# Tile 1's convolution by channel groups on 32x32 parts of TensorE, tile 0's left dense

## The chip, the cores and the metric

The kernel runs on all 8 cores of one Trainium2 chip. Each core takes 8 of the 64 batches and does the same work on them; the cores exchange nothing. The metric is the device time of the slowest core in microseconds (us), median over the runs. In one core TensorE (PE) multiplies, VectorE (DVE), ScalarE (ACT) and GpSimd (POOL) work on elements, and transfers are issued by SyncE (SP) and by ACT on queues of their own.

## What is computed

x has the shape (64, 32, 512): batch, channel (or token), feature. The reference, cut to its spine:

```
h  = sum over k of softmax(mlp(cond))[b, k] * weight[k] @ x[b] + bias        # channel mixing, 32 x 32 for each batch
q, k, v = h Wq, (h Wc) Wk, (h Wc) Wv;  q, k rotated;  a = softmax(q k^T / 4) v Wo   # 32 heads of 16
x1 = x + a
y  = conv1d(x1, weight (32, 8, 9), padding 4, 4 groups) + cond @ c_weight^T + bias  # along the 512 features
z  = y W^T + b + 2 * sum over e of softmax(y Wr)[e] * (y A[e]^T) Bm[e]^T     # 4 experts, rank 8
out = x1 + z
```

The convolution has 9 taps along the feature axis and 4 groups: each of 8 output channels reads only the 8 input channels of its own group.

## The kernel before

**Tiles.** A core's 8 batches are two tiles (T = 2) of four batches: 4 x 32 = 128 rows, one for each (batch, channel). The program is written engine by engine, and the order of calls at the end of each engine's block is the order in which that engine works; semaphores tie the engines together. `mm` stands for a multiplication's handle, `then_inc` raises a semaphore, `wait_ge` waits for one. In `pe.matmul(out, a, b)` the operand a is held in the array (the weight load, PEld) and b is streamed through it.

**Precision.** Multiplications of plain f32 show in the profile as two instructions each; f32r ones (the _hi and _lo parts, where a number is split in a rounded part and its rest) as one. So the profile has x12 where the program has 6 f32 multiplications.

**Phases.** The 512 features are held as NP = 4 phases of M = 128: feature 4m + p stands at place m of phase p. For the convolution the kernel wants rows (phase, channel) instead of (batch, channel). `turn_phases` (L475) does this on TensorE: 16 multiplications of a 32x32 piece of the identity with a 32x128 piece of x1, each on its own 32 rows and 32 columns of the array. ACT and DVE copy the result from PSUM to `x1_ph` (`phase_rows`, L895 and L722). `convolve` (L486) then has, for each batch, three multiplications (d = 0, 1, 2: the shift by a whole place) of `x1_ph` with a dense 128x128 matrix `wconv`, which holds the nine taps, the four phases and all 32 channels; three quarters of its entries outside the groups are zero. They add to a bias that DVE laid into the PSUM bank before (`lay_bias`, L724).

**Feed-forward.** ACT rounds the convolution's result to `conv_hi` (L897) and DVE forms the rest `conv_lo` (L730). For each tile t and each half n of the output columns there are three groups of four multiplications: first (hi x hi, L505), rest (hi x lo, L511), low (lo x hi, L516). Half 0 also carries the 36 gate and low-rank columns, and so is 292 columns wide; half 1 has 256. When half 0 is done (semaphore g_mm) DVE and ACT work out the gate in a chain of small steps: maximum (L737), exponential with its sum (L908), reciprocal (L741), scaling (L743), product `low` (L746), rounding (L903), rest (L752). `lora_turn` (L524) transposes the result on TensorE, ACT copies it (`low_copy`, L913), and `lora` (L532) adds the low-rank part and the bias to each half. `second_residual` (L765) adds x1, and each half is stored, half 0 by SP (L268) and half 1 by ACT (L917).

**Weights.** SP issues all loads of inputs at the start, one after another, `late` (with `wconv`) before `wf`. SP also spreads `val` to `val_blk` by eight transfers from SBUF to SBUF (L264).

Of the kernel before, what the change touches and what calls it, by code (L numbers as in the profile page):

```python
# [10 lines left out]
P = 128  # L11
# [15 lines left out]
TAPS = 9  # L27
E, R = 4, 8
# [11 lines left out]
LATE = {"wconv": 3 * P}  # L40
FH = F // 2
OUTER = {"half_0": FH, "gates": GW, "half_1": FH}


BATCHES_ACT, BATCHES_DVE = slice(0, 2), slice(2, NB)
# [10 lines left out]
def build(nc, first, condition, mixing, x_tok, latent_w, wq, tables, wo, late, wf, wlora, out):  # L56
# [10 lines left out]
    with ctx:  # L67

# [29 lines left out]
        wconv = late_sb[:, late_cols["wconv"]].rearrange("r (d n) -> r d n", d=3)  # L98

# [41 lines left out]
        wo_raw = sb("wo_raw", [P, NC, F])  # L141
        conv_hi, conv_lo = sb("conv_hi", [P, T, NP, P], f32r), sb("conv_lo", [P, T, NP, P], f32r)
# [35 lines left out]
        def conv_columns(t): return ps_y(t).rearrange("m (b q o) -> m b q o", b=NB, q=NP)  # L178
        def in_batches(a, t): return a[:, t, :, :].rearrange("m q (b o) -> m b q o", o=C)
        SPLIT_FIRST, SPLIT_LAST = (2, 3), (0, 1)  # L180
# [10 lines left out]
        def ps_logit(t): return ps_logits(t)[:, 0:KMIX]  # L191
# [36 lines left out]
        att_hi_ready, att_lo_ready, rows_dve, rows_act, conv_hi_ready, conv_lo_ready = (  # L228
            sem("att_hi_ready"), sem("att_lo_ready"), sem("rows_dve"), sem("rows_act"), sem("conv_hi_ready"),
            sem("conv_lo_ready"))  # L230
        low_hi_ready, low_lo_ready = sem("low_hi_ready"), sem("low_lo_ready")
        phases_mm, bias_laid = sem("phases_mm"), sem("bias_laid")
# [5 lines left out]


        def by_phase_from(batches): return ps[:, 2 * batches.start:2 * batches.start + 2, 0:M]  # L240
        def by_phase_to(t, batches): return x1_ph[:, t, batches, 1:M + 1]

        @block.sync
        def _(sp):
# [27 lines left out]
        def _(pe):  # L272
# [202 lines left out]
            def turn_phases(t):  # L475

                pe.wait_ge(x1_ready, t + 1)
                pe.wait_ge(att_lo_ready, T)
                for b in range(NB):
                    tok = slice(C * b, C * b + C)  # L480
                    for p in range(NP):
                        mm = pe.matmul(bank(b // 2, b % 2)[C * p:C * p + C, 0:M], table("ident")[tok, tok],
                                       x1[tok, t, p * M:(p + 1) * M], start=True, stop=True)
                mm.then_inc(phases_mm, 1)

            def convolve(t, batches):  # L486
                if t == 0:
                    pe.wait_ge(late_in, 16)
                    pe.wait_ge(edges_cleared, 1)
                pe.wait_ge(rows_dve, t + 1)  # L490
                pe.wait_ge(rows_act, t + 1)
                pe.wait_ge(bias_laid, t + 1)
                for b in batches:
# [19 lines left out]
            def feed_forward_low(t, n):  # L513
                pe.wait_ge(conv_lo_ready, t + 1)
                for q in range(NP):
# [88 lines left out]
        def _(dve):  # L604
# [113 lines left out]
            def phase_rows(t):  # L718
                dve.wait_ge(phases_mm, t + 1)
                if t == 0:  # L720
                    dve.wait_ge(edges_cleared, 1)
                dve.tensor_copy(by_phase_to(t, BATCHES_DVE), by_phase_from(BATCHES_DVE)).then_inc(rows_dve, 1)  # L722

            def lay_bias(t):  # L724

                dve.wait_ge(x1_ready, t + 1)
                dve.tensor_copy(ps_y(t).rearrange("m (b q o) -> m b q o", b=NB, q=NP),
                                conv_bias[:, NB * t:NB * t + NB, :].unsqueeze(2).to_broadcast([P, NB, NP, C])).then_inc(bias_laid, 1)

            def conv_low(t):  # L730
                dve.wait_ge(conv_hi_ready, t + 1)
                dve.tensor_tensor(in_batches(conv_lo, t), conv_columns(t), in_batches(conv_hi, t).bitcast(f32), ALU.subtract)\  # L732
                   .then_inc(conv_lo_ready, 1)
# [86 lines left out]
            gate(0)  # L820
            low_rest(0)
# [9 lines left out]
        def _(act):  # L831
# [59 lines left out]
            def phase_rows(t):  # L891
                act.wait_ge(phases_mm, t + 1)
                if t == 0:
                    act.wait_ge(edges_cleared, 1)
                act.activation(by_phase_to(t, BATCHES_ACT), by_phase_from(BATCHES_ACT), ACT.Copy).then_inc(rows_act, 1)  # L895

            def conv_high(t):  # L897
                act.wait_ge(y_mm, t + 1)
                act.activation(in_batches(conv_hi, t), conv_columns(t), ACT.Copy).then_inc(conv_hi_ready, 1)  # L899
# [249 lines left out]
```

## Time and profile before

| | |
|---|---|
| median of 2 runs | 58.02 us (58.01 to 58.04) |
| the profiled execution | 58.14 us, its span 56.3 us (core 7) |
| spans of the 8 cores | 55.1 to 56.3 us |
| PE busy | 51.7 us (92% of the span) |
| DVE, ACT, POOL busy | 31.3, 30.3, 25.8 us |
| granted TensorE clock, by core | 1.000, core 7 0.996 |

The span runs from the first to the last instruction of the slowest core; the rest of the execution's time lies around it. The chain of waits goes back from the last instruction, at each step to what released it, or to the instruction ahead on its own engine. PE has 80% of it. A busy engine may still be waiting inside its modelled instructions, since multiplications are pipelined; the spacing of rows in the chain tells more than the busy time of one.

### The profile page before, as it was taken

How to read it: one execution, taken by the hardware profiler on the slowest of the kernel's cores; microseconds unless marked ns; L12 is line 12 of the kernel's file. 1: busy time of each engine (PE TensorE's matmuls, PEld its weight loads, DVE VectorE, ACT ScalarE, POOL GpSimd, SP SyncE). 2: the span in 40 equal slices, each digit the busy share in tenths (PEclk: the TensorE clock that was granted, in tenths of full speed). 3: DMA queues.
4: the chain of work that ended last, by engine and by line, in shares of the span. 5: the costliest groups of instructions: out<-in, count | busy, mean ns of one | idle time of the engine just before them, and what ended most of it. 6: DMA issues, size and time to landing. Idle time of an engine off the chain costs nothing.

```text
span 56.3 us, 1544 instructions; the slowest of 8 cores (55.1 to 56.3 us)
## 1 busy us (share of the span) xinstructions
PE 51.7 (92%) x640; PEld 40.0 (71%) x640; DVE 31.3 (56%) x72; ACT 30.3 (54%) x68; POOL 25.8 (46%) x27
## 2 busy tenths in 40 slices
PE   4979999999999999999989999999999999999910
PEld 2327584999647786687566767786798999999900
DVE  2000249589599594199999342676396323447530
ACT  1801680154798999999988970194602404243100
POOL 6906004999659999579660027039950000000000
PEclk9999999999999999999999999999999999999999
DMA  0656999999999886200440000000000000000342
GB/s 0 156 95 140 348 266 196 218 363 427 377 359 311 350 213 136 57 0 12 95 109 12 0 0 0 0 0 12 0 0 0 0 12 0 0 0 0 108 170 95
DMA packets 3431, 6.52 MB, mean 116 GB/s; under 512 B 382, under 2 KB 2430, under 8 KB 3168
## 3 DMA queue, kind: packets, MB, share of 16 engines
q1 hardware_dynamic: 2992, 6.09, 36.7%
q10 hardware_dynamic: 432, 0.33, 1.8%
q8 instruction: 5, 0.08, 0.6%
q14 instruction: 2, 0.02, 0.1%
HBM read 5.34 MB, written 0.52 MB: 104 GB/s over the span
## 4 chain that ended last, share of the span: by engine, by line
PE 80%; ACT 7%; DMA 5%; DVE 1%; issue 1%; ACTq 0%
PE ps L495 10%; DMA first_sb<-in_first 5%; PE ps L472 4%; PE ps L461 4%; PE ps L467 4%; PE ps L505 4%; PE ps L511 4%; PE ps L516 4%; PE ps L328 4%; PE ps L433 3%; PE ps L309 3%; PE ps L334 3%; PE ps L407 3%; PE ps L446 2%; PE ps L276 2%; PE ps L294 2%
## 5 line engine op out<-in xcount | busy, mean ns | idle before, releaser
L1015 POOL TENSOR_TENSOR wf_lo<-wf_raw,wf_hi 128x548 fp32r<-128x548 f32 x4 | 5.4, 1358 | 7.2 <-ACT wf_hi L937 7.2
L1019 POOL TENSOR_TENSOR wo_lo<-wo_raw,wo_hi 128x512 fp32r<-128x512 f32 x4 | 5.1, 1281 | 1.5 <-ACT wo_hi L941 1.5
L495 PEld LDWEIGHTS ps<-late_sb,x_ph 128*128 128x128 f32 x48 | 5.6, 192 | 0.3 <-issue 0.2
L495 PE MATMUL ps<-late_sb,x_ph 128*128 128x128 f32 x48 | 5.8, 277 | 0.0
L1040 POOL TENSOR_TENSOR wq_lo<-wq_sb,wq_hi 128x512 fp32r<-128x512 f32 x4 | 5.0, 1303 | 1.2 <-ACT wq_hi L937 1.2
L276 PE MATMUL ps<-const-bfloat16-1.0 128*128 128x512 bf16 (+1 forms) x10 | 4.6, 608 | 0.8 <-PEq L1141 0.8
L865 ACT ACTIVATE k_blk<-ps,mixing_sb 128x512 f32<-128x512 f32 x8 | 4.9, 724 | 0.0
L1035 POOL MEMSET val_blk<- 128x4352 f32 x1 | 3.7, 3721 | 0.0
L607 DVE COPY mid_rows<-mid 128x256 f32<-128x256 f32 x1 | 0.3, 294 | 5.2 <-ACT mid L928 5.2
L276 PEld LDWEIGHTS ps<-const-bfloat16-1.0 128*128 128x128 bf16 x10 | 1.3, 142 | 2.5 <-issue 2.4
L732 DVE TENSOR_TENSOR conv_lo<-ps,conv_hi 128x512 fp32r<-128x512 f32 x2 | 1.4, 692 | 2.9 <-ACT conv_hi L899 2.9
L433 PE MATMUL ps<-tables_sb,prob 128*128 128x128 f32 x16 | 2.6, 286 | 0.4 <-ACT prob L880 0.3
L899 ACT ACTIVATE conv_hi<-ps 128x512 fp32r<-128x512 f32 x2 | 1.2, 598 | 3.1 <-PE ps L495 3.1
L511 PE MATMUL ps<-wf_lo,conv_hi 128*128 128x292 f32 (+1 forms) x16 | 2.9, 300 | 0.0
L694 DVE TENSOR_TENSOR prob<-ps,s_max 128x512 f32<-128x512 f32 x4 | 2.8, 691 | 0.1
L446 PE MATMUL ps<-val_blk,prob_t 128*32 128x68 f32 x128 | 2.7, 224 | 0.1
L672 DVE TENSOR_TENSOR q_rot<-ps,latent_sb 128x512 f32<-128x512 f32 x2 | 1.4, 691 | 2.5 <-PE ps L363 2.0
L505 PE MATMUL ps<-wf_hi,conv_hi 128*128 128x292 f32 (+1 forms) x16 | 2.8, 296 | 0.0
L889 ACT ACTIVATE att_hi<-ps 128x512 fp32r<-128x512 f32 x2 | 1.2, 598 | 2.9 <-PE ps L453 2.9
L446 PEld LDWEIGHTS ps<-val_blk,prob_t 128*32 128x32 f32 x128 | 2.0, 108 | 0.9 <-issue 0.5
L690 DVE TENSOR_REDUCE s_max<-ps 128x16 f32<-128x512 f32 x4 | 2.7, 681 | 0.0
L516 PE MATMUL ps<-wf_hi,conv_lo 128*128 128x292 f32 (+1 forms) x16 | 2.7, 289 | 0.0
(135 smaller groups left out, 129.0 us busy)
## 6 DMA issues: line engine op xcount, KB each, us to landing
wf_raw<-in_wf SPq DMA_DIRECT2D x1, 1096.0 KB, 15.5
wq_sb<-in_wq SPq DMA_DIRECT2D x2, 512.0 KB, 10.6
wo_raw<-in_wo SPq DMA_DIRECT2D x1, 1024.0 KB, 12.6
val_blk<-val SPq DMA_DIRECT2D x8, 68.0 KB, 2.3
latent_sb<-in_latent_w SPq DMA_DIRECT2D x1, 528.0 KB, 7.9
x_in<-in_x_tok SPq DMA_DIRECT2D x1, 512.0 KB, 6.2
tables_sb<-in_tables SPq DMA_DIRECT2D x1, 320.0 KB, 11.1
out<-q_rot SPq DMA_DIRECT2D x2, 128.0 KB, 1.8
```

The costliest lines, as they stand in the source:

```text
L276: pe.matmul(acc[:, 0:width], busy[:, 0:P], busy[:, 0:width], start=True, stop=True)
L433: mm = pe.transpose(ps_prob(t, half)[:, c * P:(c + 1) * P], prob[:, t, slots, :].rearrange("p h k -> p (h k)"), table("ident"))
L446: mm = pe.matmul(ps_att(t, half)[tok, c * HH * DV:(c + 1) * HH * DV], prob_t[:, t, half, c, tok], val_blk[:, t, b, :, quad * DV:(quad + 1) ...
L495: mm = pe.matmul(ps_y(t)[:, b * P:(b + 1) * P], x1_ph[:, t, b, d:d + M], wconv[:, d, :], start=False, stop=(d == 2), skip_group_check=True)
L505: pe.matmul(ps_outer(t, n), conv_hi[:, t, q, :], wf_hi[:, q, outer_columns(n)], start=(q == 0), stop=False)
L511: pe.matmul(ps_outer(t, n), conv_hi[:, t, q, :], wf_lo[:, q, outer_columns(n)], start=False, stop=False)
L516: mm = pe.matmul(ps_outer(t, n), conv_lo[:, t, q, :], wf_hi[:, q, outer_columns(n)], start=False, stop=(n == 0 and q == NP - 1))
L865: act.activation(k_blk[:, t, e, :, :].rearrange("p c n -> p (c n)"), ps_tk(t), ACT.Copy, scale=mixing_part("quarter")[:, e:e + 1]).then_in ...
L1015: pool.tensor_tensor(lo[:, n, :], raw[:, n, :], hi[:, n, :].bitcast(f32), ALU.subtract).then_inc(lo_ready, 1)
L1019: pool.tensor_tensor(wo_lo[:, c, :], wo_raw[:, c, :], wo_hi[:, c, :].bitcast(f32), ALU.subtract)\
L1035: pool.memset(val_blk[:, :, :, :, :], 0.0).then_inc(blocks_cleared, 1)
L1040: pool.tensor_tensor(wq_lo[:, q, :], wq_sb[:, q, :], wq_hi[:, q, :].bitcast(f32), ALU.subtract).then_inc(wq_lo_ready, 1)
```

## The change

Tile 0's convolution keeps its form: `turn_phases`, the copies, then 12 dense f32 multiplications (`convolve_all`), now in one piece. For tile 1 nothing is turned on TensorE. When x1 of tile 1 is ready, SP and ACT issue two transfers each, one for each batch, which move the 32 rows of a batch in SBUF to 128 rows (channel, phase) of `x1_ph`: 128 pieces of 512 bytes. In that order the 8 channels x 4 phases of one group are 32 neighbouring rows. `convolve_groups` has 48 f32 multiplications, each of a 32x32 piece of weights (`wgroup`) with a 32x128 piece of `x1_ph`: row part g (group), column part b (batch), three shifts d; batches 0 and 1 first, then 2 and 3. Each group has a PSUM bank of its own, rows (batch, phase, channel of the group). ACT and DVE copy two banks each to SBUF (into `hid`, which is free by then), and `turn_conv` turns the four 128x128 blocks and adds them to the laid bias by four transposing multiplications. Two multiplications of constants (`keep_clock`), whose result is not used, stand ahead of `convolve_groups`.

The input `late` grows by `wgroup` from 384 to 480 columns. On DVE the first residual of tile 0 goes ahead of the low part of tile 1's attention. The feed-forward groups are put in a new order, with `turn_conv` after the three groups of tile 0's half 0, and half of the work of (0, 1) ahead of tile 1; the last `low` group is cut in 3 + 1.

TensorE's queue before, from the turn of tile 0's phases on (names: output <- streamed, held; `k_rot` is x1, `late_sb` the weights, `const` the constants):

```order
L482 MATMUL ps<-k_rot,tables_sb 32x128 x16
L472 MATMUL ps<-wo_hi,att_lo 128x512 x4
L495 MATMUL ps<-late_sb,x1_ph 128x128 x6
L482 MATMUL ps<-k_rot,tables_sb 32x128 x16
L495 MATMUL ps<-late_sb,x1_ph 128x128 x18
L505 MATMUL ps<-wf_hi,conv_hi 128x292 x4
L511 MATMUL ps<-wf_lo,conv_hi 128x292 x4
L516 MATMUL ps<-wf_hi,conv_lo 128x292 x4
```

and the same place now:

```order
L497 MATMUL ps<-k_rot,tables_sb 32x128 x16
L487 MATMUL ps<-wo_hi,att_lo 128x512 x4
L509 MATMUL ps<-late_sb,x1_ph 128x128 x12
L291 MATMUL ps<-const-bfloat16-1.0 128x512 x2
L522 MATMUL ps<-x1_ph,late_sb 32x128 x48
L542 MATMUL ps<-wf_hi,conv_hi 128x292 x4
L548 MATMUL ps<-wf_lo,conv_hi 128x292 x4
L553 MATMUL ps<-wf_hi,conv_lo 128x292 x4
L532 MATMUL ps<-tables_sb,hid 128x4x4x8 x4
```

The second turn of phases and 12 dense multiplications are gone; 48 small ones and four transposes have come, and the held operand of the small ones is the weight.

The end of TensorE's queue, from the low group of tile 1's half 0 on (the last 12 rows):

```order
L553 MATMUL ps<-wf_hi,conv_lo 128x292 x4
L553 MATMUL ps<-wf_hi,conv_lo 128x256 x4
L561 MATMUL ps<-tables_sb,low_parts 96x128
L542 MATMUL ps<-wf_hi,conv_hi 128x256 x4
L569 MATMUL ps<-wlora_sb,low_t 128x256 x2
L548 MATMUL ps<-wf_lo,conv_hi 128x256 x4
L561 MATMUL ps<-tables_sb,low_parts 96x128
L553 MATMUL ps<-wf_hi,conv_lo 128x256 x3
L569 MATMUL ps<-wlora_sb,low_t 128x256
L553 MATMUL ps<-wf_hi,conv_lo 128x256
L569 MATMUL ps<-wlora_sb,low_t 128x256
```

Before, after the low group of tile 1's half 0:

```order
L505 MATMUL ps<-wf_hi,conv_hi 128x256 x4
L524 MATMUL ps<-tables_sb,low_parts 96x128
L511 MATMUL ps<-wf_lo,conv_hi 128x256 x4
L516 MATMUL ps<-wf_hi,conv_lo 128x256 x4
L532 MATMUL ps<-wlora_sb,low_t 128x256 x2
L505 MATMUL ps<-wf_hi,conv_hi 128x256 x4
L524 MATMUL ps<-tables_sb,low_parts 96x128
L511 MATMUL ps<-wf_lo,conv_hi 128x256 x4
L532 MATMUL ps<-wlora_sb,low_t 128x256
L516 MATMUL ps<-wf_hi,conv_lo 128x256 x4
L532 MATMUL ps<-wlora_sb,low_t 128x256
```

Behind tile 1's half 0 stood six groups of four, now four and what was cut: so there is less other work beside the gate chain of tile 1 and its transposes.

ScalarE from its copy of tile 0's phases on, before:

```order
L895 ACTIVATE x1_ph<-ps 128x2x128
L984 ACTIVATE wlora_sb<-wlora_raw 98x512
L895 ACTIVATE x1_ph<-ps 128x2x128
L899 ACTIVATE conv_hi<-ps 128x4x4x32 x2
L908 ACTIVATE g_exp,g_sum<-ps,g_max 128x4
L903 ACTIVATE low_parts<-low 128x2x32
L908 ACTIVATE g_exp,g_sum<-ps,g_max 128x4
L913 ACTIVATE low_t<-ps 96x128
```

and now (`hid` is the copy of the grouped result):

```order
L942 ACTIVATE x1_ph<-ps 128x2x128
L1043 ACTIVATE wlora_sb<-wlora_raw 98x512
L947 DMA x1_ph<-k_rot 128x1x128 x2
L956 ACTIVATE conv_hi<-ps 128x4x4x32
L951 ACTIVATE hid<-ps 128x256
L967 ACTIVATE g_exp,g_sum<-ps,g_max 128x4
L958 ACTIVATE conv_hi<-ps 128x512
L962 ACTIVATE low_parts<-low 128x2x32
L967 ACTIVATE g_exp,g_sum<-ps,g_max 128x4
L972 ACTIVATE low_t<-ps 96x128
```

The rounding of tile 1's convolution (L958) stood next to tile 0's before; now the copy and the exponential of tile 0's gate are ahead of it.

The diff, cut to what is spoken of:

```diff
-LATE = {"wconv": 3 * P}
+LATE = {"wgroup": 3 * NP * GROUP, "wconv": 3 * P}
...
+        def ps_y_group(t, g): return ps_y(t).rearrange("m (q b g o) -> m g b q o", q=NP, b=NB, g=GROUPS)[:, g, :, :, :]
+        PAIRS = (slice(1, 3), slice(5, 7))
+        def ps_conv(g): return ps[:, PAIRS[g // 2].start + g % 2, 0:M]
+        def ps_conv_pair(n): return ps[:, PAIRS[n], 0:M]
+        def whole(a, t): return a[:, t, :, :].rearrange("m q n -> m (q n)")
...
+        def x1_of(b): return x1[C * b:C * b + C, 1, :].rearrange("c (p m) -> c p m", p=NP)
+        def x1_ph_of(b): return x1_ph[:, 1, b, 1:M + 1]
...
+            sp.wait_ge(x1_ready, T)
+            sp.wait_ge(edges_cleared, 1)
+            for b in range(0, NB, 2):
+                sp.dma_start(x1_ph_of(b), x1_of(b)).then_inc(x_regrouped[b], 16)
...
+            def convolve_all():
+                pe.wait_ge(late_in, 16)
+                pe.wait_ge(edges_cleared, 1)
+                pe.wait_ge(phases_act, 1)
+                pe.wait_ge(phases_dve, 1)
+                pe.wait_ge(bias_laid, 1)
+                for b in range(NB):
                     for d in range(3):
-                        mm = pe.matmul(ps_y(t)[:, b * P:(b + 1) * P], x1_ph[:, t, b, d:d + M], wconv[:, d, :],
+                        mm = pe.matmul(ps_y(0)[:, b * P:(b + 1) * P], x1_ph[:, 0, b, d:d + M], wconv[:, d, :],
                                        start=False, stop=(d == 2), skip_group_check=True)
-                if batches[-1] == NB - 1:
-                    mm.then_inc(y_mm, 1)
+                mm.then_inc(y_mm, 1)
...
+            def convolve_groups():
+                for first in range(0, NB, 2):
+                    batches = range(first, first + 2)
+                    for b in batches:
+                        pe.wait_ge(x_regrouped[b], 16)
+                    for d in range(3):
+                        for g in range(GROUPS):
+                            rows = slice(C * g, C * g + C)
+                            for b in batches:
+                                mm = pe.matmul(ps_conv(g)[C * b:C * b + C, :], wgroup[rows, d, :], x1_ph[rows, 1, b, d:d + M],
+                                               start=(d == 0), stop=(d == 2))
+                mm.then_inc(c_mm, 1)
...
+            def turn_conv():
+
+                pe.wait_ge(bias_laid, T)
+                for n, copied in enumerate((rows_act, rows_dve)):
+                    pe.wait_ge(copied, 1)
+                    for g in range(GROUPS // 2 * n, GROUPS // 2 * (n + 1)):
+                        mm = pe.matmul(ps_y_group(1, g), conv_rows[:, 1, g, :],
+                                       table("ident").rearrange("p (b q o) -> p b q o", b=NB, q=NP),
+                                       start=False, stop=(g == GROUPS - 1), is_transpose=True, skip_group_check=True)
+                mm.then_inc(y_mm, 1)
...
-            turn_phases(0)
+            turn_phases()
             attention_out_low(1)
-            convolve(0, range(0, 2))
-            turn_phases(1)
-            convolve(0, range(2, NB))
-            convolve(1, range(NB))
+            convolve_all()
+            keep_clock(bank(0, A), 2)
+            convolve_groups()
             feed_forward_first(0, 0)
             feed_forward_rest(0, 0)
             feed_forward_low(0, 0)
+            turn_conv()
+            feed_forward_first(0, 1)
+            feed_forward_rest(0, 1)
             feed_forward_first(1, 0)
             feed_forward_rest(1, 0)
             feed_forward_low(1, 0)
-            feed_forward_first(0, 1)
+            feed_forward_low(0, 1)
             lora_turn(0)
-            feed_forward_rest(0, 1)
-            feed_forward_low(0, 1)
+            feed_forward_first(1, 1)
             lora(0, 0)
             lora(0, 1)
-            feed_forward_first(1, 1)
+            feed_forward_rest(1, 1)
             lora_turn(1)
-            feed_forward_rest(1, 1)
+            feed_forward_low(1, 1, range(0, 3))
             lora(1, 0)
-            feed_forward_low(1, 1)
+            feed_forward_low(1, 1, range(3, NP))
             lora(1, 1)
...
             attention_low(0)
+            first_residual(0)
             attention_low(1)
-            first_residual(0)
             lay_bias(0)
-            phase_rows(0)
+            phase_rows()
             first_residual(1)
             lay_bias(1)
-            phase_rows(1)
             lora_rest()
             conv_low(0)
-            conv_low(1)
+            conv_rows_copy()
             gate_max(0)
             gate(0)
+            conv_low(1)
             low_rest(0)
...
+            def regroup():
+                act.wait_ge(x1_ready, T)
+                for b in range(1, NB, 2):
+                    act.dma_start(x1_ph_of(b), x1_of(b)).then_inc(x_regrouped[b], 16)
+
+            def conv_rows_copy():
+                act.wait_ge(c_mm, 1)
+                act.activation(conv_rows[:, 1, 0:GROUPS // 2, :], ps_conv_pair(0), ACT.Copy).then_inc(rows_act, 1)
...
+            phase_rows()
             act.wait_ge(wlora_in, 16)
             act.activation(wlora_sb[:, :], wlora_raw[:, :], ACT.Copy).then_inc(wlora_hi_ready, 1)
-            phase_rows(1)
+            regroup()
             conv_high(0)
+            conv_rows_copy()
+            gate_exp(0)
             conv_high(1)
-            gate_exp(0)
             low_high(0)
...
+def conv_groups(w):
+
+    out = np.zeros((GROUPS, GROUP, NP, 3, NP, GROUP), np.float32)
+    for p in range(NP):
+        for q in range(NP):
+            for d in range(3):
+                tap = NP * (d - 1) + p - q + TAPS // 2
+                if 0 <= tap < TAPS:
+                    out[:, :, p, d, q, :] = w[:, :, tap].reshape(GROUPS, GROUP, GROUP).swapaxes(1, 2)
+    return out.reshape(P, 3 * NP * GROUP)
```

## Rows read from the trace of the kernel before

**Rows 1.** The page: its first line, and the granted clock in 40 slices.

```profile
span 56.3 us, 1544 instructions; the slowest of 8 cores (55.1 to 56.3 us)
...
PEclk9999999999999999999999999999999999999999
```

**Rows 2.** Chain of waits, in order of time: start us, us, what.

```profile
3.05 12.18 DMA wq_sb<-in_wq
...
37.19 0.93 PE ps L461 x4
...
39.05 0.43 PE ps L482 x32
39.48 1.13 PE ps L472 x4
40.61 1.34 PE ps L495 x12
...
42.38 4.21 PE ps L495 x36
46.59 0.54 PE ps L505 x4
...
49.83 0.49 PE ps L505 x4
50.32 0.11 PE ps L524
...
51.38 0.23 PE ps L532 x2
...
52.67 0.28 PE ps L532
...
53.43 0.13 PE ps L532
...
53.59 0.42 DVE q_rot L765
```

**Rows 3.** Timeline, 40 to 53 us: start us, us, engine, line, instruction.

```profile
40.64 0.69 DVE L716 TENSOR_TENSOR k_rot<-ps,x_in 128x512 f32<-128x512 f32 x1 [0.55 <-PE ps L472]
...
48.60 0.19 ACT L908 ACTIVATION_READ_ACCUMULATOR g_exp<-ps,g_max 128x1 f32 x1
...
49.29 0.19 DVE L746 TENSOR_TENSOR low<-ps,g_scaled 128x32 f32<-128x32 f32 x1
...
51.47 0.19 DVE L752 TENSOR_TENSOR low_parts<-low,low_parts 128x32 fp32r<-128x32 f32 x1 [0.32 <-ACT low_parts L903]
...
52.23 0.27 ACT L913 ACTIVATE low_t<-ps 96x128 fp32r<-96x128 f32 x1 [0.80 <-PE ps L524]
...
52.56 0.19 PEld L532 LDWEIGHTS ps<-wlora_sb,low_t 98*128 98x128 f32 x1
...
52.98 0.42 DVE L765 TENSOR_TENSOR q_rot<-ps,k_rot 128x256 f32<-128x256 f32 x1 [0.66 <-PE ps L532]
```

**Rows 4.** Chain of waits: scores and values, small parts of TensorE's array.

```profile
23.50 1.08 PE ps L422 x64
24.58 0.44 PE ps L385 x32
```

**Rows 5.** Line L264, transfers to val_blk issued between 24 and 35 us.

```profile
L264 SPq DMA_DIRECT2D val_blk<-val x4: 585/587/588, 25.8 to 27.6; - x4
...
DMA to landing us min/median/max: 2.1/2.3/2.6
```

**Rows 6.** The first transfer of line L264, issued at 18.0 us.

```profile
DMA to landing us min/median/max: 3.8/3.8/3.8
```

**Rows 7.** DMA queues between 24 and 35 us, share of 16 engines in these 11 us.

```profile
q1 hardware_dynamic: 634, 0.31, 12.0%
```

**Rows 8.** The page: what came from HBM in the whole span.

```profile
HBM read 5.34 MB, written 0.52 MB: 104 GB/s over the span
```

More of the change, by code:

```diff
@@ L27 @@
 TAPS = 9
+GROUP = 8
+GROUPS = C // GROUP
 E, R = 4, 8
@@ L176, in ps_low, with conv_columns @@
         def ps_low(t): return bank(t, BB)[0:3 * ER, P:2 * P]
-        def conv_columns(t): return ps_y(t).rearrange("m (b q o) -> m b q o", b=NB, q=NP)
+        def conv_columns(a): return a.rearrange("m (b q o) -> m b q o", b=NB, q=NP)
         def in_batches(a, t): return a[:, t, :, :].rearrange("m q (b o) -> m b q o", o=C)
+        def ps_y_group(t, g): return ps_y(t).rearrange("m (q b g o) -> m g b q o", q=NP, b=NB, g=GROUPS)[:, g, :, :, :]
[3 more added lines that the diff above has]
+        def whole(a, t): return a[:, t, :, :].rearrange("m q n -> m (q n)")
         SPLIT_FIRST, SPLIT_LAST = (2, 3), (0, 1)
@@ L227, in build @@
             sem("o_mm"), sem("att_ready"), sem("att_turned"), sem("x_mm"), sem("x1_ready"))
-        att_hi_ready, att_lo_ready, rows_dve, rows_act, conv_hi_ready, conv_lo_ready = (
-            sem("att_hi_ready"), sem("att_lo_ready"), sem("rows_dve"), sem("rows_act"), sem("conv_hi_ready"),
-            sem("conv_lo_ready"))
+        att_hi_ready, att_lo_ready, conv_hi_ready, conv_lo_ready = (
+            sem("att_hi_ready"), sem("att_lo_ready"), sem("conv_hi_ready"), sem("conv_lo_ready"))
+        x_regrouped = [sem(f"x_regrouped_{b}") for b in range(NB)]
+        phases_mm, phases_act, phases_dve = sem("phases_mm"), sem("phases_act"), sem("phases_dve")
+        c_mm, rows_act, rows_dve = sem("c_mm"), sem("rows_act"), sem("rows_dve")
         low_hi_ready, low_lo_ready = sem("low_hi_ready"), sem("low_lo_ready")
-        phases_mm, bias_laid = sem("phases_mm"), sem("bias_laid")
+        bias_laid = sem("bias_laid")
         y_mm, g_mm, z_mm = sem("y_mm"), sem("g_mm"), sem("z_mm")
@@ L237, in build, with by_phase_to @@
         block = ctx.enter_context(nc.Block())
+        BATCHES_ACT, BATCHES_DVE = slice(0, 2), slice(2, NB)
         def by_phase_from(batches): return ps[:, 2 * batches.start:2 * batches.start + 2, 0:M]
-        def by_phase_to(t, batches): return x1_ph[:, t, batches, 1:M + 1]
+        def by_phase_to(batches): return x1_ph[:, 0, batches, 1:M + 1]
+        def x1_of(b): return x1[C * b:C * b + C, 1, :].rearrange("c (p m) -> c p m", p=NP)
+        def x1_ph_of(b): return x1_ph[:, 1, b, 1:M + 1]
         @block.sync
@@ L482, in turn_phases @@
                         mm = pe.matmul(bank(b // 2, b % 2)[C * p:C * p + C, 0:M], table("ident")[tok, tok],
-                                       x1[tok, t, p * M:(p + 1) * M], start=True, stop=True)
+                                       x1[tok, 0, p * M:(p + 1) * M], start=True, stop=True)
                 mm.then_inc(phases_mm, 1)
[L486 to L493, printed above, removed]
+            def convolve_all():
[5 more added lines that the diff above has]
+                for b in range(NB):
@@ L511, in feed_forward_rest, with feed_forward_low @@
                     pe.matmul(ps_outer(t, n), conv_hi[:, t, q, :], wf_lo[:, q, outer_columns(n)], start=False, stop=False)
-            def feed_forward_low(t, n):
+            def feed_forward_low(t, n, phases=range(NP)):
                 pe.wait_ge(conv_lo_ready, t + 1)
-                for q in range(NP):
+                for q in phases:
                     mm = pe.matmul(ps_outer(t, n), conv_lo[:, t, q, :], wf_hi[:, q, outer_columns(n)], start=False,
@@ L889, in attention_high, with phase_rows, conv_rows_copy @@
                 act.activation(att_hi[:, t, :, :].rearrange("p c n -> p (c n)"), ps_turned(t), ACT.Copy).then_inc(att_hi_ready, 1)
[L891 to L895, printed above, removed]
+            def phase_rows():
+                act.wait_ge(phases_mm, 1)
+                act.wait_ge(edges_cleared, 1)
+                act.activation(by_phase_to(BATCHES_ACT), by_phase_from(BATCHES_ACT), ACT.Copy).then_inc(phases_act, 1)
+            def regroup():
+                act.wait_ge(x1_ready, T)
+                for b in range(1, NB, 2):
+                    act.dma_start(x1_ph_of(b), x1_of(b)).then_inc(x_regrouped[b], 16)
+            def conv_rows_copy():
+                act.wait_ge(c_mm, 1)
+                act.activation(conv_rows[:, 1, 0:GROUPS // 2, :], ps_conv_pair(0), ACT.Copy).then_inc(rows_act, 1)
             def conv_high(t):
                 act.wait_ge(y_mm, t + 1)
-                act.activation(in_batches(conv_hi, t), conv_columns(t), ACT.Copy).then_inc(conv_hi_ready, 1)
+                if t == 0:
+                    act.activation(in_batches(conv_hi, t), conv_columns(ps_y(t)), ACT.Copy).then_inc(conv_hi_ready, 1)
+                else:
+                    act.activation(whole(conv_hi, t), ps_y(t), ACT.Copy).then_inc(conv_hi_ready, 1)
             def low_high(t):
```

36 lines of the change are left out of this document (22 added, 14 removed).

## The prediction

> **What bounds the kernel now.** I read the page's first line and its clock row first: the clock stays at its upper level, 2.4 GHz, in all 40 slices, so no stretch of the trace pays for a slow clock [rows 1]. Then the chain of waits. The reader is to see that from 37.19 us to the end it never leaves TensorE except for the last DVE addition of 0.42 us [rows 2]; ACT and DVE finish what they owe before TensorE asks. What shortens TensorE's queue there shortens the kernel, as long as that cover holds. Last the timeline of the tail, for how long the gate's chain of small steps needs, since the change takes away work that now covers it [rows 3].
>
> All sums are made in the profiled execution: last addition ends at 54.01 us, 58.14 us in all, which is 0.12 us above the median of 58.02.
>
> **Up to the convolution: nothing.** On DVE the first residual (0.69) goes ahead of tile 1's low part of the attention (of the same 128x512 form, so also 0.69). Tile 0's x is complete at 37.19 [rows 2], so the two end near 38.6; TensorE wants the low part at 39.05, where its 32x32 turn starts. That leaves 0.4 us of cover, and the bias, another 0.7, ends at 39.3, ahead of the copy of the turned phases. If this cover failed, each 0.1 us would be paid in full. The input `late` grows by 48 KB of 5.34 MB read [rows 8]. All loads share the wait of 12.18 us for wq [rows 2]: at most 12.18 x 48/5340 = 0.11 us, at least nothing, as wq is issued before it. I take 0 and keep 0.1 for the range.
>
> **TensorE, convolution.** Removed: the second turn, 0.43; and of 5.55 us (1.34 + 4.21) of dense multiplications a half. One instruction is 1.34/12 = 0.112 us; the 36 behind the turn take 4.21 instead of 36 x 0.112 = 4.02, so 0.19 is the price of coming back from small parts to the whole array [rows 2]. Tile 0's 24 instructions run from 40.61 in one piece: 2.68, to 43.29.
>
> Added, in order:
> - keep_clock, two single-pass multiplications of 512 columns: 2 x 0.93/4 = 0.46, to 43.75 [rows 2].
> - The 48 small multiplications, 96 instructions. No row shows this form. The values (L385) take 0.44 for 32 instructions behind others of their mode, so 1.32 for 96; the scores (L422), eight parts in turn as here, take 1.08 for 64, so 1.62 [rows 4]. The turn's 0.43 for 32 says 1.29 [rows 2]. The second half uses other columns of the array than the first and can start while that drains, so I take 1.45, between the two.
> - Coming back from small parts: 0.19, once as before.
> - turn_conv, four transposing multiplications at 0.11, as L524: 0.44 [rows 2]. Its output is scattered in pieces of 8; I price that at nothing, as it adds no pass, and keep 0.2 for it. Its inputs are hidden: the copies of the banks (under 0.7) run beside the three groups of tile 0's half 0, 3 x 0.54 = 1.62.
>
> **The transfers.** x1 of tile 1 is ready at 40.64 + 0.69 = 41.33 [rows 3], so SP and ACT issue at 41.38. The nearest rows are the spreads of val: 128 pieces as here, issued each 0.59 us, landing 2.1 to 2.6 us after issue [rows 5], or 3.8 while the loads are still running [rows 6]. At 41.38 nothing else moves, so 2.1: batches 0 and 1 land at 43.5, before TensorE is free at 43.75. Batches 2 and 3, issued at 41.97, land at 44.1; TensorE wants them some 0.65 later than the first, at 44.4. So by the spreads alone no wait is left. But the spreads came on one queue. In 11 us, 634 packets, four such transfers and a few more, took 12.0% of the 16 engines [rows 7], 1.32 us, or about 0.33 for one: two at each 0.59 us keep all engines full. Starting at 41.38 + 2.1 - 0.33 = 43.15, the first pair lands at 43.8, the second at 44.5. I take this: 0.1 us of wait.
>
> The Trainium skill, "DMA: Bandwidth & Descriptors", § Queues, rings and completion order, says the same of the mechanism: the SP and ACT queues have rings on the same 16 engines. With queues that were independent the sum would be 0.1 lower; no row of this trace has both queues moving data inside SBUF.
>
> So the small multiplications end, with the return to the whole array, at 43.75 + 0.1 + 1.45 + 0.19 = 45.49, against 46.59. With turn_conv, which comes later, TensorE has gained 46.59 - 45.93 = 0.66 us.
>
> **The tail gives most of it back.** Half 0 of tile 0 ends at 45.49 + 1.62 = 47.11; turn_conv at 47.55; first and rest of (0, 1), 0.97, at 48.52. Tile 1's rounding on ACT stands behind the gate's exponential, which ends 0.59 after the gate's columns (48.79 against 48.20) [rows 3]: 47.70, then 0.6: 48.3, in time by 0.2. DVE's low part follows `low` (1.28 after the columns, 49.48 - 48.20 [rows 3]) and ends at 49.1, wanted at 49.6. Tile 1's half 0 ends at 50.15, the low group of (0, 1) at 50.62, its transpose at 50.73, the first group of (1, 1) at 51.21.
> - lora(0): ACT is free of the second exponential at 50.15 + 0.59 = 50.74, copies for 0.27 [rows 3], 51.04. A weight load with nothing ahead of it costs 0.27: in the trace it starts at 52.56, and the multiplication, 0.12, is over at 52.95 (52.67 + 0.28) [rows 2, 3]. So 51.37 instead of 51.21: 0.16 lost. Two of them end at 51.60, the rest group at 52.08.
> - The transpose of tile 1: its parts come 51.66 - 49.83 = 1.83 after the gate's columns [rows 2, 3], at 51.98. Before, 2.26 us of other work (49.83 to 52.09) covered this; now 50.15 to 52.08 is 1.93. With the start of the load 0.1 lost: transpose done at 52.29, three of the low group at 52.65.
> - lora(1, 0): the copy runs 52.33 to 52.60, the load starts at 52.66, so the multiplication at 52.93: 0.28 lost, where before 0.16 was (0.28 - 0.12) [rows 2].
> - The last two halves lie 0.25 apart instead of 0.6, but DVE needs 0.42 for each: lora(1, 0) is done at 53.05, so the additions end at 53.50 and 53.92. Before, the last one ended 0.45 after TensorE [rows 2]; now 0.62.
>
> Sum: -0.66 on TensorE, +0.38 of new waits in front of the low-rank multiplications, +0.17 of DVE at the end, 0.02 of rounding: last addition at 53.92 instead of 54.01, 58.05 for this execution, **57.9 us** for the median. The stores start at the same distance from the additions and cost what they cost.
>
> **Rivals.**
> 1. *The tail does not give back.* If TensorE takes the low-rank inputs without the load's exposed 0.27, and the small parts run at 1.32 with no wait for transfers, the groups end at 45.26; the tail has 0.44 of transposes and 6.97 - 0.16 = 6.81 of the old work (46.59 to 53.56), TensorE ends at 52.5, the last addition at 53.13: 57.1. For it: 0.3 of these waits rest on my modelling of loads. Against: the chain shows one such stall in full [rows 2].
> 2. *The transfers land late*, slower than before. The place is TensorE's first wait in convolve_groups; from 43.75 on each 0.1 us is paid in full, and nothing else stands in the queue. At 3.8 us [rows 6] the first pair lands at 45.2: +1.3, 59.3. Against: those 3.8 were met with the loads running; the later four had 2.1 to 2.6 [rows 5]. At 2.6 it is +0.4, 58.3, inside the range.
> 3. *The clock falls.* TensorE would do the grouped part and what follows at 1.2 GHz: 1.45 + 1.62 doubled is +3.1, 61.0. Against: the scores and values, similar small parts with waits, had the upper level throughout [rows 1, 4], and keep_clock stands ahead. The Trainium skill, "TensorE: Matmul & The Clock Gate", § What's actually happening, says that the clock is granted by how busy TensorE has recently been; that rule speaks against a change that puts a wait for a transfer ahead of small multiplications. Nothing in this trace shows a fall.
> 4. *The parts do not run beside each other.* If the parts that share rows took turns, 48/4 times 0.22 (a dense multiplication's time, 2 x 0.112) is 2.68: +1.2, 59.2. Against: the turn does 16 in 0.43, four on each set of rows [rows 2]; 16/4 x 0.22 would be 0.9.
>
> **Chances and range.** Forecast (57.5 to 58.4) 0.63, with part-late transfers up to 58.8 another 0.08; rival 1 0.18; rival 2 in full 0.05; rivals 3 and 4 0.03 each. The range takes in rival 1 at 57.1 and, above, late transfers (+0.4), the small parts at 1.62 (+0.17), 0.1 for the larger input and 0.2 for the scattered output: 57.1 to 58.8. Two per cent (1.16 us) is about what I hold this measurement to tell from no change. Faster than 56.86 would need more than rival 1, 0.05, taken from its chance; slower than 59.18 are rivals 2 to 4, 0.11; the rest, 0.84, lies within.
>
> **What would show it.** Dense multiplications of tile 0 in one piece of 2.7 us; the transfers landing 2.1 to 2.7 after issue; 96 small instructions in 1.3 to 1.6; a TensorE row with idle time before L569 and L561 named by ACT and DVE; the two last additions back to back. I am wrong if the wait before L522 is over 0.5 us, if a clock slice shows 5, or if the two sides of the tail (0.66 gained, 0.55 given back) are not both seen.

## The result, and the profile after

The change was forecast at 57.9 us, a shade faster than before; it is a shade slower. The ratio of its time to the time before is 1.0049, with a 95% interval of 1.0028 to 1.0069: +0.28 us, where -0.1 was forecast. The medians of the runs compared are 57.8 us before and 58.1 us now; inside two per cent, but clear of zero and on the other side of it. In many executions of every kernel, and in all of those of e1, e2, e3 and e9, some cores of the chip were granted about 0.87 of the full clock, so the experiments below are compared by the mean span of the cores that had the full clock, against the same mean of the kernel before on the same chip (55.5 to 55.6 us). What stands behind +- there is a 95% interval of the difference of the two means. In that measure the change, run once more with the last three experiments (e0 below), is at +0.30 +- 0.08 us.

The page of the profile of the change, first its head, TensorE's busy tenths in 40 slices and the granted clock:

```profile
span 56.4 us, 1640 instructions; the slowest of 8 cores (55.5 to 56.4 us)
...
PE 51.6 (92%) x686; PEld 39.1 (69%) x686; DVE 31.1 (55%) x72; ACT 30.2 (54%) x68; POOL 25.8 (46%) x27
...
PE   4999999999999999999799999999999799999900
...
PEclk9999999999999999999999999999999999999999
```

The clock is whole, as before [rows 1]; TensorE is as busy as before in sum, but has a thinner slice (a 7) near 44 us that was not there. The chain of waits, the slowest core, core 6 (start us, us, what), to be held against [rows 2]:

```profile
39.42 1.14 PE ps L487 x4
...
40.58 0.70 DVE k_rot L754
...
41.31 2.56 DMA x_ph<-k_rot
43.87 0.14 issue
44.00 1.58 PE ps L522 x91
45.58 0.74 PE ps L542 x4
...
47.39 0.44 PE ps L532 x4
...
49.86 1.02 PE ps L553 x8
50.88 0.11 PE ps L561
50.99 0.47 PE ps L542 x4
51.46 0.47 PE ps L569 x2
51.93 0.47 PE ps L548 x4
52.40 0.23 PE ps L561
52.63 0.35 PE ps L553 x3
52.98 0.01 issue
52.99 0.40 PE ps L569
```

Before, this stretch never left TensorE. Now it goes by DVE (tile 1's first residual), a transfer of 2.56 us, and back to TensorE at 44.00. L522 are the small multiplications, 1.58 us; L542 behind them takes 0.74 instead of 0.54, the return to the whole array. What TensorE waited ahead of L522, from the timeline (L291 are the two multiplications of constants, over at 43.66):

```profile
43.06 0.60 PE L291 MATMUL ps<-const-bfloat16-1.0 128*128 128x512 bf16 x2
...
44.00 1.58 PE L522 MATMUL ps<-x_ph,late_sb 32*32 32x128 f32 x96 [0.35 <-DMA x_ph<-k_rot]
```

In the tail two L569 take 0.47 where two L532 took 0.23, the second transpose L561 0.23 where one takes 0.11, and the last but one L569 0.40 where 0.28 stood. The end, from the timeline:

```profile
52.99 0.19 PEld L569 LDWEIGHTS ps<-wlora_sb,low_t 98*128 98x128 f32 x1 [0.22 <-ACT low_t L972]
...
53.42 0.76 DVE L813 TENSOR_TENSOR q_rot<-ps,k_rot 128x256 f32<-128x256 f32 x2 [0.55 <-PE ps L569]
```

The weight load of lora(1, 0) names ACT's copy as what it waited for, and both last additions now run back to back on DVE. The last one ends at 54.18 us, against 54.01 before, though L487 had started 0.06 us earlier than its counterpart. On all eight cores the chain has the same pieces: transfer 2.52 to 2.56, small multiplications 1.58.

### The profile page after: what moved, and what is told of

It reads as the page before. It is cut to its first block, busy times and chain, and to the rows that moved or that the text cites. A ratio compares the mean times of both kernels' runs of the same rounds, so it can differ in the third digit from the quotient of the medians.

```text
span 56.4 us, 1640 instructions; the slowest of 8 cores (55.5 to 56.4 us)
## 1 busy us (share of the span) xinstructions
PE 51.6 (92%) x686; PEld 39.1 (69%) x686; DVE 31.1 (55%) x72; ACT 30.2 (54%) x68; POOL 25.8 (46%) x27
## 4 chain that ended last, share of the span: by engine, by line
PE 74%; DMA 9%; ACT 7%; DVE 3%; issue 1%; DVEq 1%; ACTq 0%
DMA first_sb<-in_first 5%; DMA x_ph<-k_rot 5%; PE ps L542 4%; PE ps L487 4%; PE ps L476 4%; PE ps L482 4%; PE ps L343 4%; PE ps L548 4%; PE ps L324 3%; PE ps L448 3%; PE ps L553 3%; PE ps L349 3%; PE ps L522 3%; PE ps L422 3%; PE ps L461 2%; PE ps L291 2%
## 5 line engine op out<-in xcount | busy, mean ns | idle before, releaser
L291 PE MATMUL ps<-const-bfloat16-1.0 128*128 128x512 bf16 (+1 forms) x12 | 5.2, 568 | 0.8 <-PEq L1213 0.8
L291 PEld LDWEIGHTS ps<-const-bfloat16-1.0 128*128 128x128 bf16 x12 | 1.5, 133 | 2.5 <-issue 2.4
L542 PE MATMUL ps<-wf_hi,conv_hi 128*128 128x292 f32 (+1 forms) x16 | 3.0, 306 | 0.0
L509 PEld LDWEIGHTS ps<-late_sb,x_ph 128*128 128x128 f32 x24 | 2.8, 192 | 0.1
L509 PE MATMUL ps<-late_sb,x_ph 128*128 128x128 f32 x24 | 2.8, 275 | 0.0
L324 PEld LDWEIGHTS ps<-mix_blk,x_in 128*128 128x128 f32 x16 | 2.4, 213 | 0.4 <-DVE mix_blk L677 0.4
L932 ACT ACTIVATE prob_t<-ps 128x512 f32<-128x512 f32 x4 | 2.4, 594 | 0.4 <-PE ps L448 0.3
```

The costliest lines, as they stand in the source:

```text
L291: pe.matmul(acc[:, 0:width], busy[:, 0:P], busy[:, 0:width], start=True, stop=True)
L324: mm = pe.matmul(ps_hid(t)[:, q * P:(q + 1) * P], x_in[:, t, q * M:(q + 1) * M], mix_blk[:, t, :, :].rearrange("r b o -> r (b o)"), start= ...
L509: mm = pe.matmul(ps_y(0)[:, b * P:(b + 1) * P], x1_ph[:, 0, b, d:d + M], wconv[:, d, :], start=False, stop=(d == 2), skip_group_check=True)
L542: pe.matmul(ps_outer(t, n), conv_hi[:, t, q, :], wf_hi[:, q, outer_columns(n)], start=(q == 0), stop=False)
```

## Experiments

**e1: the tail in another order.** Transpose of the grouped result one group earlier, tile 1's half 0 finished one group earlier, and the rounding ahead of the exponential on ACT.

```diff
             feed_forward_rest(0, 0)
+            turn_conv()
             feed_forward_low(0, 0)
-            turn_conv()
             feed_forward_first(0, 1)
-            feed_forward_rest(0, 1)
             feed_forward_first(1, 0)
             feed_forward_rest(1, 0)
             feed_forward_low(1, 0)
-            feed_forward_low(0, 1)
+            feed_forward_rest(0, 1)
             lora_turn(0)
+            feed_forward_low(0, 1)
             feed_forward_first(1, 1)
             lora(0, 0)
             lora(0, 1)
-            feed_forward_rest(1, 1)
+            feed_forward_rest(1, 1, range(0, 1))
             lora_turn(1)
-            feed_forward_low(1, 1, range(0, 3))
+            feed_forward_rest(1, 1, range(1, NP))
+            feed_forward_low(1, 1, range(0, 2))
             lora(1, 0)
-            feed_forward_low(1, 1, range(3, NP))
+            feed_forward_low(1, 1, range(2, NP))
             lora(1, 1)
...
             conv_rows_copy()
-            gate_exp(0)
             conv_high(1)
+            gate_exp(0)
```

On DVE the low part of tile 1 also moved ahead of tile 0's gate (behind its maximum).

> The change with another order alone: turn_conv goes ahead of the low group of (0, 0), tile 1's rounding ahead of tile 0's gate exponential on ACT, and tile 1's half 0 is finished one group earlier, so that rest and low of (0, 1) and all of (1, 1) lie behind it. Theory 1 (the gain of the convolution is lost in waits of the tail for gate, transpose and low-rank copy, in the trace of the change 0.24 + 0.12 + 0.28 us and 0.17 of DVE at the end): about 0.7 us of these go, 57.4 us against 57.8 before and 58.1 for the change. Theory 2 (the tail is bound by TensorE's work, and those waits only stand where others would stand): within 0.1 of the change, 58.1.

Measured: -0.24 +- 0.18 us against before; once more, with more runs, the expectation being

> e1_early_turn once more, unedited. Theory 1: 0.4 to 0.5 us under the change and 0.2 under before, in the mean span of cores at full clock; if the order is no gain, the same as the change.

-0.20 +- 0.09, which is 0.50 under the change on the same chip. The chain of e1, core 2, at full clock:

```profile
43.29 1.58 PE ps L522 x93
...
50.73 0.23 PE ps L569 x2
50.97 0.12 PE ps L548
51.08 0.07 issue
51.15 0.28 PE ps L561
...
52.03 0.16 PE ps L569
...
52.22 0.78 DVE q_rot L814 x2
```

From the first small multiplication to the end of the last addition it takes 53.00 - 43.29 = 9.71 us, in the change 54.18 - 44.00 = 10.18. The same work in another order is 0.47 us shorter: theory 1 holds. The two L569 are at 0.23 and the last but one at 0.16; only the second transpose still waits (0.07 + 0.28 instead of 0.11). The 0.7 expected was too much by that and by DVE, whose two additions still take 0.78 in a row behind lora(1, 0).

**e4: the old order of the feed-forward,** all else as in the change:

```diff
             turn_conv()
+            feed_forward_first(1, 0)
+            feed_forward_rest(1, 0)
+            feed_forward_low(1, 0)
             feed_forward_first(0, 1)
+            lora_turn(0)
             feed_forward_rest(0, 1)
-            feed_forward_first(1, 0)
-            feed_forward_rest(1, 0)
-            feed_forward_low(1, 0)
             feed_forward_low(0, 1)
...
```

> The change with the feed-forward order of before; turn_conv stays behind the low group of (0, 0), and tile 1's first group comes right behind it. Theory 1 (stalls in the tail depend on how much work lies behind tile 1's half 0): the first group of tile 1 waits 0.75 us for its rounding on ACT, the later stalls shrink to the 0.16 of before, in sum 0.2 slower than the change, 58.3. Rival: the new order was the loss, and with the old one the 0.66 us of the convolution show: 57.5.

Measured: +0.57 +- 0.18 us, about 0.3 above the change. The chain of core 2 shows where:

```profile
46.76 0.17 DVE g_max L784
...
46.96 0.36 ACT g_exp L966 x2
47.32 0.50 ACT conv_hi L957
...
47.85 0.80 PE ps L542 x4
```

TensorE's next group waits for tile 1's rounding, which waits for the exponential of tile 0's gate. So the new order that came with the change earned its place; it was not the loss. This holds for ACT's order as it is in the change: the old order together with tile 1's rounding ahead of that exponential was not run.

**e2: no wait for the transfers.** They take x instead of x1, and so can be issued earlier, SP's by 3.4 us and ACT's by 1.7. Tile 1's convolution then leaves out the attention's part, so the kernel's result is not that of the reference; this is a measurement of the wait and no way to save it. The same holds for e5 and e11.

```diff
-        def x1_of(b): return x1[C * b:C * b + C, 1, :].rearrange("c (p m) -> c p m", p=NP)
+        def x1_of(b): return x_in[C * b:C * b + C, 1, :].rearrange("c (p m) -> c p m", p=NP)
...
-            sp.wait_ge(x1_ready, T)
+            sp.wait_ge(x1_ready, 1)
...
-                act.wait_ge(x1_ready, T)
+                act.wait_ge(x1_ready, 1)
```

> The four transfers take tile 1's rows of the input x instead of x1, and are issued when tile 0's first residual is done, some 3 us earlier; tile 1's convolution is then of x, the work is the same. Theory 1: the wait ahead of the small multiplications (44.00 instead of 43.70 us) goes, -0.3 us against the change: 57.8. Theory 2 (the transfers are covered, what was lost lies behind them): 58.1. In the trace the 96 small instructions still take 1.5 to 1.6 us, from about 43.7.

Measured: -0.33 +- 0.14 us, so some 0.6 under the change (+0.30 in that measure). The chain of core 2:

```profile
39.68 2.73 PE ps L509 x24
...
42.46 0.38 PE ps L291
42.84 1.52 PE ps L522 x93
```

From the end of L487 (39.68) the small multiplications start after 3.16 us; in the change after 44.00 - 40.56 = 3.44. The trace thus bears out 0.28 us of wait plus 0.06 in the small multiplications. The spans of these few runs moved by more; the better pair e10 and e11 below, which differ in the same edit, says 0.34 (each of the two is known to 0.1). Theory 1 again.

**e3: without keep_clock.**

```diff
             convolve_all()
-            keep_clock(bank(0, A), 2)
             convolve_groups()
```

> The two keep_clock multiplications ahead of the small ones are left out. Theory 1: they lie inside the wait for the transfers (0.46 of 0.76 us), so nothing changes: 58.1, clock 1.0. Rival: their 0.46 us was paid, 57.7. Second rival: without them the clock falls to its lower level in the idle 0.76 us and the feed-forward runs slower, 59 us or more.

Measured: +0.20 +- 0.14, as the change. TensorE's idle stretch is then 0.7 us and cores 2 and 3 of the profiled run still had a clock of 1.000 and 0.998: neither a cost nor, here, a use of these two multiplications is seen.

**e5: 16 parts in turn.** As e2, and:

```diff
-                for first in range(0, NB, 2):
-                    batches = range(first, first + 2)
+                for first in range(0, NB, NB):
+                    batches = range(first, first + NB)
```

> As e2_early_source (transfers of the input x, issued early; the convolution of tile 1 is of x), but the 48 small multiplications go over all four batches in turn, so over 16 parts of the array instead of 8. Theory A (a part can take its next multiplication only when the last has run, 0.22 us for 8 in turn, which made 14 ns per instruction and 1.52 us in e2): three turns of 0.22 and the drain, 0.9 to 1.0 us; 0.5 us less than e2. Theory B (14 ns is what one 32x32 instruction costs): 1.5 us again, as e2.

Measured: -0.32 +- 0.14 us against before, no less than e2. The weight loads of L522 (timeline, start us, us), first of e2, core 2, then of e5, core 1:

```profile
42.77 1.32 PEld L522 LDWEIGHTS ps<-x_ph,late_sb 32*32 32x32 f32 x96 [0.43 <-issue]
```

```profile
42.89 1.22 PEld L522 LDWEIGHTS ps<-x_ph,late_sb 32*32 32x32 f32 x96 [0.43 <-issue]
```

96 of them take 13.8 ns each with 8 parts and 12.7 with 16. Theory A is out: twice the parts give 0.1 us, not 0.5. That an instruction of this kind costs 12 to 14 ns in a long row is what these rows show; what sets it is open, the more so as the turn of phases has 32 of them in 0.23 us.

**e9: one queue.** SP issues all four transfers.

```diff
-            for b in range(0, NB, 2):
+            for b in range(NB):
                 sp.dma_start(x1_ph_of(b), x1_of(b)).then_inc(x_regrouped[b], 16)
...
-            regroup()
```

> The change with all four transfers issued by SP, one after another, each 0.60 us. Theory C (two queues in the same 16 engines slow each other, and that made 2.55 us of the ACT queue's transfers against 2.2 of SP's): each lands 2.1 us after issue, the last at 45.3, so TensorE waits twice, 58.6 us in all. Theory D (2.2 to 2.55 is what a scattered transfer of 128 x 512 bytes takes, alone too): landings stay at 2.2 and up, the time the same or above 58.6.

Measured: +1.14 +- 0.18 us: the fourth is issued only at 42.13, on a core whose L487 ends at 39.47, and TensorE waits twice. What it was for are the landings: issue durations and time to landing of the transfers, the change (core 6) by SP, by ACT, and then e9 (core 3):

```profile
L279 SPq DMA_DIRECT2D x_ph<-k_rot x2: 602/607/612, 41.3 to 41.9; - x2
DMA to landing us min/median/max: 2.2/2.2/2.2
...
L947 ACTq DMA_DIRECT2D x_ph<-k_rot x2: 654/744/835, 41.3 to 42.0; - x2
DMA to landing us min/median/max: 2.5/2.5/2.6
```

```profile
L279 SPq DMA_DIRECT2D x_ph<-k_rot x4: 588/588/607, 40.2 to 42.1; - x4
...
DMA to landing us min/median/max: 2.1/2.2/2.2
```

SP's transfers land after 2.2 us, with the other queue at work or without it. ACT's take 0.3 longer in the change, on all eight cores. e9, which has no transfer of ACT's, cannot say whether that is their queue or SP's transfers beside them, and its 2.1 to 2.2 is what theory C expected. e2 says more, as ACT issues there 1 us after the last of SP's. On core 2 ACT's two still took 2.4 to 2.5, but on core 0:

```profile
L947 ACTq DMA_DIRECT2D x_ph<-x_in x2: 612/621/630, 38.8 to 39.4; - x2
DMA to landing us min/median/max: 2.2/2.2/2.3
```

So the 0.3 is no fixed price of ACT's queue, and theory C is not out. The 16 engines are nearly full while all four transfers of the change move, as their busy tenths in 40 slices from 41.3 to 45 us show (core 6):

```profile
DMA  0000000000000047789798999988630000000000
```

In e9 (core 3) their share stays between 0.18 and 0.75 from 41.5 to 43.8 us. The issue on ACT is also longer (0.65 to 0.84 us against 0.60), but that alone does not explain it: an issue of 0.71 us was followed by the landing after 2.2 in e5 (core 0) and after 2.5 in the change (core 1). How much of the 0.3 is sharing and how much the issue, no run separates. One of SP's own two took 3.1 to 3.7 us in e2, on every core; TensorE did not wait for it on core 2, and what made it late is open.

**e7: work in the wait.** The order of e1 with 16 parts, and tile 0's first group moved into the wait for the transfers.

```diff
             keep_clock(bank(0, A), 2)
+            feed_forward_first(0, 0)
             convolve_groups()
-            feed_forward_first(0, 0)
             feed_forward_rest(0, 0)
```

> The change, with the order of e1_early_turn, with 16 parts in turn, and with the first group of tile 0's feed-forward between keep_clock and the small multiplications, where TensorE waited for transfers. By theory A and theory 1: TensorE does 0.54 us of work in the wait, and the small multiplications take 1.0 instead of 1.58: 0.4 to 0.6 us under e1, 0.6 to 0.9 under before, 57.1 us. By theory B (14 ns an instruction, whatever the parts), and since all four transfers must have landed: 0.1 under e1 at most.

Measured: -0.17 +- 0.15 us, no better than e1. The chain of core 6:

```profile
39.59 2.69 PE ps L509 x24
...
42.31 0.61 ACT conv_hi L957
...
42.96 0.80 PE ps L542 x4
43.76 1.42 PE ps L522 x79
```

The group waits for ACT's rounding of tile 0, which ends 0.65 us after the dense convolution, nearly as late as the first transfers; and it pays 0.80 for 0.54.

**e8: the wider input alone,** in the kernel before (`LATE` and the array as in the change).

> The kernel before with the wider input alone (late_sb of 480 instead of 384 columns, 48 KB more from HBM). Theory 1: it costs nothing that can be seen, 57.8, the same as before. Rival: 0.1 us later arrival of wq shows in every core: 57.9 to 58.0, and then a third of what the change lost is this.

Measured: +0.04 +- 0.13: nothing seen. The interval does not exclude the 0.1 of the rival.

**e0, e10, e11: what adds up.** On one chip: the change again; e1 with the second transpose one multiplication later and three of the low group ahead of lora(1, 0); and that with the early transfers of e2.

```diff
-            feed_forward_rest(1, 1, range(0, 1))
+            feed_forward_rest(1, 1, range(0, 2))
             lora_turn(1)
-            feed_forward_rest(1, 1, range(1, NP))
-            feed_forward_low(1, 1, range(0, 2))
+            feed_forward_rest(1, 1, range(2, NP))
+            feed_forward_low(1, 1, range(0, 3))
             lora(1, 0)
-            feed_forward_low(1, 1, range(2, NP))
+            feed_forward_low(1, 1, range(3, NP))
             lora(1, 1)
```

> The change itself, unedited, for a comparison on the same chip as the next three. All theories: 0.2 to 0.3 us above before, in the mean span of cores at full clock.

> As e1_early_turn, but the transpose of tile 1's low-rank part stands one multiplication later (after two of the rest group of (1, 1)), and three of the low group, not two, stand ahead of lora(1, 0). In the trace of e1 the transpose still waited some 0.2 us. Theory 1: this goes, 0.1 to 0.2 under e1, 0.4 under before. Rival (the wait is the transpose's own weight load, wherever it stands): the same as e1.

> e10_later_turn with transfers of the input x, issued early, as in e2 (the convolution of tile 1 is of x). If the transfer wait and the tail's waits are separate costs they add: 0.3 us under e10, 0.7 under before. If the tail waits for something else than TensorE's order, little or nothing under e10.

| kernel | mean span at full clock, against before | ratio of times, 95% interval |
|---|---|---|
| e0, the change | +0.30 +- 0.08 us | 1.0042 (0.9969 to 1.0116) |
| e1b, other order | -0.20 +- 0.09 us | 0.9885 (0.9771 to 0.9998), 2 runs |
| e10, transpose later | -0.20 +- 0.08 us | 0.9955 (0.9913 to 0.9997) |
| e11, and no wait for transfers | -0.54 +- 0.09 us | 0.9882 (0.9810 to 0.9955) |

e10 is no better than e1, so the rival was right in the result, though not in its reason. The chain of e10 (core 3) says why:

```profile
44.23 1.58 PE ps L522 x91
...
52.13 0.23 PE ps L561
52.36 0.24 PE ps L548 x2
52.60 0.36 PE ps L553 x3
52.95 0.17 PE ps L569
```

The wait at the transpose fell to 0.12 (0.23 against 0.11), but what it gave went to the third multiplication of the low group: lora(1, 0) ends 53.12 - 44.23 = 8.89 us after the first small multiplication, in e1 52.19 - 43.29 = 8.90, and the two additions of DVE follow from there in both. Both e1 and e10 are faster than the kernel before, by 0.2 us, and than the change, by 0.5 us; e10 is the one whose times bear it out with more than two runs. Against it e11, whose result is not the reference's, gains 0.34 us, what the transfer wait is worth: the wait and the tail's stalls add, since they lie one behind the other on TensorE.

## Why the prediction was wrong

The mechanism came as written: a gain on TensorE in the convolution, waits at the low-rank multiplications, transposes and copies hidden, two additions back to back. But the result is the small difference of two sums of half a microsecond, and three terms off by 0.1 to 0.2 us turned its sign. The 58.1 us measured lies inside the stated range; what came out the other way is the direction. In the trace of the change, by the prediction's own steps:

- *Up to the convolution: nothing.* As forecast, as far as is seen: the wider input shows no cost by itself (e8), and L487 starts at 39.42 against 39.48.
- *Dense part in one piece, 2.68.* Right: 2.68 to 2.73 in e2, e5 and e7. keep_clock 0.46, measured 0.43.
- *The transfers: 0.1 us of wait.* **The step that failed.** TensorE was ready at 39.42 + 1.14 + 2.68 + 0.43 = 43.67 and started at 44.00: 0.33. Half of the miss is a term that the prediction put at nothing: 0.14 us pass from the landing to the first multiplication, on all eight cores. The other half is a landing about 0.1 later than forecast, counted from L487. The forecast had both first transfers complete at 43.8, delayed from 2.1 us after issue to 2.4 by full engines. In the trace SP's landed after 2.2 and only ACT's after 2.56, at 43.87, and ACT's set the start. That 43.8 came so near is in part luck, as the delay was forecast for both queues and fell on one. The sentence on shared engines, drawn from the Trainium skill, "DMA: Bandwidth & Descriptors", § Queues, rings and completion order, agrees with the trace: the 16 engines are seven tenths to over nine tenths busy while the four transfers move (the DMA row under e9). What sharing is worth in ACT's landing is not measured by itself. With this wait alone at its measured size the forecast would have been 0.1 us slower than before instead of 0.1 faster.
- *Small multiplications: 1.45.* 1.58, near the upper row (1.62). That the second half starts while the first drains was argued from parts, and e5 shows that the parts are not what bounds them. 0.13 lost.
- *Return to the whole array 0.19, turn_conv 0.44.* 0.20 and 0.44, the scattered output free.
- So TensorE gained 46.53 - 45.78 - 0.44 = 0.31 us (46.53 is 46.59 less the 0.06 of the earlier start), not 0.66.
- *New waits of the tail: 0.38.* 0.24 at lora(0) instead of 0.16, 0.12 at the transpose (0.10), 0.28 at lora(1, 0) less the 0.16 of before: 0.48. Right in place, short by 0.1 at lora(0).
- *DVE's two additions, 0.17.* The last one ends at 54.18, TensorE at 52.99 + 0.40 + two multiplications of 0.12 = 53.63: 0.55 us between them, before 0.45, so 0.10 and not 0.17.

Sum: -0.31 + 0.48 + 0.10 = +0.27. The trace gives 54.18 - (54.01 - 0.06) = +0.23, the 0.04 being that groups of 256 columns took 0.47 instead of 0.48. The whole time moved by 0.28, the cores' mean span by 0.30. e1 and e2 show on the chip that both halves are real: taking away the tail's waits brings 0.4 to 0.5, the transfers' 0.3.

Of the signs that the prediction named for being wrong one came: of the 0.66 gained only 0.31 is seen, while the 0.55 to be given back came as 0.58. Of the rivals, 2 came in its mildest form: the place and the rule that each 0.1 is paid in full were right, and the first pair was complete 2.56 us after its issue, where the sum had 2.4. Rival 1 is what e1 nearly is, by another order. Rivals 3 and 4 did not come; without keep_clock either (e3) the clock stayed. That the clock rule in "TensorE: Matmul & The Clock Gate" of the Trainium skill, § What's actually happening, spoke against the change is not borne out at this length of wait: TensorE stood idle for 0.7 us in e3 and its granted clock stayed at 1.000 (core 2).

## What to carry to other kernels

When the likeliest sum is a tenth of its parts, the sign is not forecast, however well the steps are understood: the forecast should then say "either way" and weigh which terms can move. Taking work off the engine that bounds a kernel also takes away the cover of the small chains behind it; here 0.5 us of the waits it opened could be removed by order alone. A transfer inside SBUF as a step of the critical path cost 2.2 to 2.5 us here and 0.14 before the first use, and where two queues issue at once the later of the two sets the start: price each by a row with both at work, or allow for a spread of 0.3.

## What the runs showed of the hardware

- Transfers of 64 KB in 128 rows of 512 bytes, issued on both queues at once, landed 2.2 us after issue from SP and 2.5 from ACT on all eight cores of the change. SP's took 2.1 to 2.2 with no other queue at work too (e9). ACT's, issued 1 us after the last of SP's, took 2.2 to 2.3 on core 0 of e2 and 2.4 to 2.5 on core 2.
- From the landing to the first multiplication that waited for it 0.14 us passed, on all eight cores of the change.
- 32x32 parts in a long row cost 12.7 to 13.8 ns an instruction, hardly less with 16 parts than with 8 (e5): 48 f32 multiplications took 1.4 to 1.6 us, where 12 dense ones take 2.68.
- A multiplication whose held operand comes late cost 0.16 (before [rows 2]) to 0.28 us (L569 in the change) more than its place in a row; the multiplication of 256 columns itself takes 0.12.
